# Gated attention and a mixture of experts in one kernel: four probability buffers, reordered loads, waits and table work

## The edit

Six edits. (1) Four `prob` buffers in place of two, so the exponential of tile 2 waits for no turn. (2) SyncE issues the four small loads (biases, gates) ahead of x; ScalarE rounds the two context tiles before it waits for the gates; VectorE takes the statistics of x before the low parts of queries and keys. (3) TensorE's down products of the shared expert wait for the low parts of the hidden chunks piece by piece, the last chunk only ahead of its own products. (4) In the second round the roundings of the shared down weights (`down_hi`, `down_lo`) come earlier. (5) In the last stretch the tables 0 and 1 are filled after the fifth chunk's gate and up products (was: the fourth), and finished after the fifth chunk's hidden product. (6) In the experts `table_values` is moved ahead of the half block's sum.

```diff
@@ -157,7 +157,7 @@
             A.update(
                 attT=[sa(f"attT{i}", [P, KD, L], F32R) for i in range(2)],
                 xlT=[sa(f"xlT{i}", [P, LT, KD, P], F32R) for i in range(2)],
-                prob=[sa(f"prob{i}", [P, L]) for i in range(2)],
+                prob=[sa(f"prob{i}", [P, L]) for i in range(LT)],
                 silu=[sa(f"silu{i}", [P, L]) for i in range(3)],
                 xn=[sa(f"xn{i}", [P, D]) for i in range(2)],
                 routT=sa("routT", [P, KD, 2, E], F32R),
@@ -432,11 +432,11 @@
             sp.dma_start(A["wqk"][:, 1, :], Wk).then_inc(wqk_loaded, 16)
             sp.dma_start(A["rout"], wg_router).then_inc(wqk_loaded, 16)
             load_ctx(0)
-            load_x(0)
             sp.dma_start(A["b_qk"][:, 0:1], bq.rearrange("(d a) -> d a", a=1)).then_inc(small_loaded, 16)
             sp.dma_start(A["b_qk"][:, 1:2], bk.rearrange("(d a) -> d a", a=1)).then_inc(small_loaded, 16)
             sp.dma_start(g_raw[:, 0:1], g_xattn.partition_broadcast(P)).then_inc(small_loaded, 16)
             sp.dma_start(g_raw[:, 1:2], g_ffn.partition_broadcast(P)).then_inc(small_loaded, 16)
+            load_x(0)
             load_shared()
             sp.wait_ge(consts_done, 2)
             for q in range(2):
@@ -722,15 +722,13 @@
 
             def soft(f, mt):
                 act.wait_ge(max_done, f * LT + mt + 1)
-                if mt >= 2:
-                    act.wait_ge(tp_psum, unit(f, f"att{mt - 2}")[0] + 1)
-                act.activation(A["prob"][mt % 2][:], bank[2 + mt % 2][:], ACT.Exp,
+                act.activation(A["prob"][mt][:], bank[2 + mt % 2][:], ACT.Exp,
                                bias=A["neg_max"][:, mt:mt + 1], accum_out=A["psum_row"][:, mt:mt + 1]
                                ).then_inc(exp_done, 1)
 
             def norm_prob(f, mt):
                 act.wait_ge(recip_done, f * LT + mt + 1)
-                act.activation(A["prob"][mt % 2][:], A["prob"][mt % 2][:], ACT.Copy,
+                act.activation(A["prob"][mt][:], A["prob"][mt][:], ACT.Copy,
                                scale=A["r_row"][:, mt:mt + 1]).then_inc(prob_done, 1)
 
             def norm_x2(f, lt):
@@ -765,11 +763,10 @@
                 m = P if i < KS - 1 else HALF
                 act.activation(hT_hi[0:m, i, :], A["silu"][i % 3][0:m, :], ACT.Copy).then_inc(h_hi_done, 1)
 
+            ctx_hi(0, 0)
+            ctx_hi(0, 1)
             act.wait_ge(small_loaded, 16 * 4)
             act.activation(tanh_g[:], g_raw[:], ACT.Tanh).then_inc(tanh_done, 1)
-
-            ctx_hi(0, 0)
-            ctx_hi(0, 1)
             qk_hi_part(0, 0)
             qk_hi_part(0, 1)
             norm_x(0, 0)
@@ -822,8 +819,8 @@
                 if shared:
                     shared_h_hi(r - 1, 3)
                 if first:
-                    down_hi(0)
-                    down_hi(1)
+                    for k in range(4):
+                        down_hi(k)
                 if shared:
                     shared_silu(r - 1, 4)
                 if front:
@@ -831,11 +828,12 @@
                     att_hi(r, 3)
                 if shared:
                     shared_h_hi(r - 1, 4)
+                if first:
+                    for k in range(4, KS):
+                        down_hi(k)
+                if shared:
                     shared_silu(r - 1, 5)
                     shared_h_hi(r - 1, 5)
-                if first:
-                    for k in range(2, KS):
-                        down_hi(k)
                 if r == 0:
                     gate_up_hi(0)
                     gate_up_hi(1)
@@ -1264,9 +1262,9 @@
 
             ctx_lo(0, 0)
             ctx_lo(0, 1)
+            stats_x(0)
             qk_lo_part(0, 0)
             qk_lo_part(0, 1)
-            stats_x(0)
             for r in range(B):
                 shared, first = r > 0, r == 1
                 if shared:
@@ -1316,16 +1314,20 @@
                 att_lo(r, 3)
                 if shared:
                     shared_h_lo(r - 1, 4)
+                    if first:
+                        down_lo(2)
+                        down_lo(3)
                     shared_h(r - 1, 5)
                     shared_h_lo(r - 1, 5)
+                    if first:
+                        down_lo(4)
+                        down_lo(5)
                 else:
                     gate_up_lo(0)
                     gate_up_lo(1)
                     dve.wait_ge(tanh_done, 1)
                 for lt in range(LT):
                     add_attended(r, lt)
-                    if first:
-                        down_lo(2 + lt)
                 if r + 1 < B:
                     ctx_lo(r + 1, 0)
                     ctx_lo(r + 1, 1)
@@ -1358,8 +1360,8 @@
             table_values(1, 1)
             shared_h(last, 3)
             shared_h_lo(last, 3)
+            shared_h(last, 4)
             finish_tables(0)
-            shared_h(last, 4)
             shared_h_lo(last, 4)
             shared_h(last, 5)
             shared_h_lo(last, 5)
@@ -1413,6 +1415,10 @@
                 def weights(p):
                     if left:
                         expert_weight_lo(e + 1, 1 - q, p)
+
+                def next_values():
+                    if not (isinstance(e, int) and e + 4 >= E):
+                        table_values(e + 4, q)
 
                 def body(n):
                     make_eh(0, n)
@@ -1436,6 +1442,7 @@
                     make_pair(n)
                     h_lo(2, n)
                     weights(DOWN)
+                    next_values()
 
                 def four():
                     body(MAIN)
@@ -1448,8 +1455,6 @@
                     pass_event(dve, half_added, e)
 
                 rest_of_expert(dve, e, four, three)
-                if not (isinstance(e, int) and e + 4 >= E):
-                    table_values(e + 4, q)
 
             main_experts(dve, dve_expert)
 
@@ -1520,7 +1525,7 @@
 
             def turn_prob(f, mt):
                 pe.wait_ge(prob_done, f * LT + mt + 1)
-                turn(f, f"att{mt}", [A["prob"][mt % 2][:, c * P:(c + 1) * P] for c in range(KD)])
+                turn(f, f"att{mt}", [A["prob"][mt][:, c * P:(c + 1) * P] for c in range(KD)])
 
             def attend(f, lt):
                 if lt >= 2:
@@ -1572,15 +1577,22 @@
 
             def shared_down(s, lt):
                 cols = slice(lt * P, (lt + 1) * P)
+                if lt >= 2:
+                    pe.wait_ge(shared_added, LT * s + lt - 1)
+                else:
+                    pe.wait_ge(h_done, KS * s + KS - 1)
+                ps = bank[4 + lt % 2]
+                for k in range(KS - 1):
+                    if lt == 0 and k == 0:
+                        pe.wait_ge(h_lo_done, KS * s + KS - 2)
+                        if s == 0:
+                            pe.wait_ge(sw_ready, 2 * KS)
+                    elif lt == 0 and k == KS - 2:
+                        pe.wait_ge(h_lo_done, KS * s + KS - 1)
+                    product(ps[:], [hT_hi[:, k, cols], hT_lo[:, k, cols]], [dn_hi[:, k, :], dn_lo[:, k, :]],
+                            k == 0, False)
                 if lt == 0:
                     pe.wait_ge(h_lo_done, KS * s + KS)
-                    pe.wait_ge(sw_ready, 2 * KS)
-                elif lt >= 2:
-                    pe.wait_ge(shared_added, LT * s + lt - 1)
-                ps = bank[4 + lt % 2]
-                for k in range(KS - 1):
-                    product(ps[:], [hT_hi[:, k, cols], hT_lo[:, k, cols]], [dn_hi[:, k, :], dn_lo[:, k, :]],
-                            k == 0, False)
                 pe.matmul(ps[:], hT_hi[:, KS - 1, cols], dn_hi[:, KS - 1, :], start=False, stop=False)
                 pe.matmul(ps[:], hT_hi[0:HALF, KS - 1, cols], dn_lo[0:HALF, KS - 1, :], start=False, stop=True
                           ).then_inc(down_done, 1)
@@ -1682,11 +1694,10 @@
             logits(B - 1, 3)
             shared_gate_up(B - 1, 0)
             rank_rows()
-            for t in range(1, 4):
+            for t in range(1, 5):
                 shared_gate_up(B - 1, t)
             fill_table(0, 0, 0)
             fill_table(1, 1, 0)
-            shared_gate_up(B - 1, 4)
             shared_gate_up(B - 1, 5)
             shared_down(B - 1, 0)
             shared_down(B - 1, 1)
```

## What the kernel has to compute

```python
x = x + jnp.tanh(g_xattn[0]) * attention(_layernorm(x), ctx)   # B, L, D = 4, 512, 512; ctx 4 x 512 x 256
x = x + jnp.tanh(g_ffn[0]) * _moe_block(_layernorm(x))         # T = B * L = 2048 rows

def attention(logits, feats):            # per batch
    query = feats @ Wq.T + bq            # 512 x 128
    key = feats @ Wk.T + bk
    att = softmax(query @ key.T)         # 512 x 512
    return logits @ att.T

def _moe_block(x2d):                     # T, D, F, E, TOP_K = 2048, 512, 352, 32, 6
    scores = jax.nn.softmax(x2d @ wg_router.T, axis=-1)
    topk_w, topk_idx = jax.lax.top_k(scores, TOP_K)
    topk_w = topk_w / (jnp.sum(topk_w, axis=-1, keepdims=True) + 1e-20)
    # a row's place in its expert: its rank among the rows that chose the expert; C = 768 places
    g = xe @ w_gate; u = xe @ w_up       # xe: the rows of one expert
    ye = (silu(g) * u) @ w_down
    y = sum over a row's experts of ye * topk_w
    sh = jax.nn.silu(x2d @ ws_gate) * (x2d @ ws_up) @ ws_down      # width 2 * F = 704
    return y + sh
```

## Where the time went without the edit

| | |
|---|---|
| time, median of 3 runs | 1125.82 us (1124.72 to 1128.72) |
| the profiled execution: time, span | 1123.7 us, 1122.0 us |
| TensorE matmuls (PE) busy | 1040.7 us (93%) |
| VectorE (DVE) busy | 722.1 us (64%) |
| ScalarE (ACT) busy | 573.0 us (51%) |
| GpSimd (POOL) busy | 448.9 us (40%) |
| mean granted TensorE clock | 0.975 |

### Its profile

How to read it: one execution, slowest core, us unless ns; L and a number is a source line. 1 busy time by engine, 2 the same in 40 slices (tenths; PEclk the granted TensorE clock), 3 DMA queues, 4 the chain that set the end, 5 groups by cost and what they waited for, 6 DMA issues and landing times.

```text
span 1122.0 us, 18094 instructions
## 1 busy us (share of the span) xinstructions
PE 1040.7 (93%) x5657; PEld 903.1 (80%) x5659; DVE 722.1 (64%) x1471; ACT 573.0 (51%) x1040; POOL 448.9 (40%) x422
## 2 busy tenths in 40 slices
PE   4798899998998999999999999999999999999995
PEld 3677677787776888988888888888888888888884
DVE  2556735636474777777777777777777767677551
ACT  2566345354222365555555565565555655556552
POOL 1110200200101164655565656655456545665433
PEclk9789999999998999999999999999999999999998
DMA  8010120100121576777767767777668776677734
GB/s 301 25 57 1 57 75 1 48 28 1 66 87 52 181 196 176 166 176 192 191 158 164 202 174 178 162 173 194 167 173 171 179 203 149 176 166 180 204 64 57
DMA packets 84355, 150.70 MB, mean 134 GB/s; under 512 B 8240, under 2 KB 43312, under 8 KB 84304
## 3 DMA queue, kind: packets, MB, share of 16 engines
q0 software_dynamic: 26000, 61.23, 28.2%
q1 hardware_dynamic: 58304, 88.81, 23.9%
HBM read 113.71 MB, written 36.31 MB: 134 GB/s over the span
## 4 chain that ended last, share of the span: by engine, by line
PE 72%; DVE 11%; ACT 6%; issue 6%; DVEq 2%; DMA 1%; POOL 1%; SPq 0%; ACTq 0%; POOLq 0%
PE bank L1468 19%; PE bank L1469 19%; PE bank L1470 19%; PE bank L1678 5%; PE bank L1724 4%; PE bank L1490 2%; PE bank L1612 1%; DVEq L349 1%; ACT e_full L685 1%; DVE vals L1220 1%; ACT half_lo L895 1%; PE bank L1749 1%; PE bank L1750 1%; DVE vals L1221 1%; DVE attT L1006 1%
## 5 line engine op out<-in xcount | busy, mean ns | idle before, releaser
L571 POOL DMA_INDIRECT out<-ys,add_idx x115 | 245.8, 2137 | 222.9 <-ACT ys L893 197.3
L1468 PE MATMUL bank<-eT,e_full 128*128 128x448 f32 (+1 forms) x512 | 183.6, 359 | 4.0 <-issue 4.0
L1470 PE MATMUL bank<-eT,e_full 128*128 128x448 f32 (+1 forms) x512 | 180.7, 353 | 0.0
L1469 PE MATMUL bank<-eT,e_full 128*128 128x448 f32 (+1 forms) x512 | 180.5, 352 | 0.0
L562 POOL DMA_INDIRECT eg<-xn_rows,idx x128 | 142.2, 1111 | 78.9 <-issue 27.7
L1468 PE MATMUL bank<-e_down,ehT 128*128 128x512 f32 (+1 forms) x288 | 113.9, 395 | 6.7 <-DVE ehT L1406 6.4
L906 ACT ACTIVATE eh<-bank 128x448 f32<-128x448 f32 (+1 forms) x64 | 33.5, 523 | 163.2 <-PE bank L1470 163.2
L1469 PE MATMUL bank<-e_down,ehT 128*128 128x512 f32 (+1 forms) x288 | 112.9, 392 | 0.0
L1470 PE MATMUL bank<-e_down,ehT 128*128 128x512 f32 (+1 forms) x288 | 112.5, 391 | 0.0
L532 POOL TENSOR_SCALAR ve<-mv 128x1 f32<-128x1 f32 (+1 forms) x20 | 5.7, 286 | 255.4 <-DVE mv L1106 227.3
L1468 PEld LDWEIGHTS bank<-eT,e_full 128*128 128x128 f32 x512 | 96.2, 188 | 10.1 <-issue 5.1
(11 more groups left out here) (213 smaller groups left out, 2343.0 us busy)
## 6 DMA issues: line engine op xcount, KB each, us to landing
raw<-in_L_ffn_w_gate SPq DMA_DIRECT2D x32, 704.0 KB, 5.4
raw<-in_L_ffn_w_up SPq DMA_DIRECT2D x32, 704.0 KB, 5.6
raw<-in_L_ffn_w_down SPq DMA_DIRECT2D x32, 512.0 KB, 3.8
raw<-in_L_ffn_w_down SPq DMA_DIRECT2D x32, 192.0 KB, 3.9
x_sb<-in_x SPq DMA_DIRECT2D x4, 1024.0 KB, 8.8
xn_rows<-xn SPq DMA_DIRECT2D x16, 256.0 KB, 2.0
out<-x_sb SPq DMA_DIRECT2D x16, 256.0 KB, 2.0
ctx_sb<-in_ctx SPq DMA_DIRECT2D x4, 512.0 KB, 4.4
```

The source lines that it names most:

```text
L571: pool.indirect_dma_start(out=out_rows, in_=ys[j][0:rows, :], in_offset=None, out_offset=bass.IndirectOffsetOnAxis(ap=add_of(q, j)[0:rows, ...
L1468: pe.matmul(ps, lhs[0], rhs[0], start=start, stop=False)
L1469: pe.matmul(ps, lhs[0], rhs[1], start=False, stop=False)
L1470: return pe.matmul(ps, lhs[1], rhs[0], start=False, stop=stop)
```

## Expected

TensorE was taken to bound the kernel (93% busy), so closed waits count: 5 (start) + 9 (buffers) + 1 (down weights) + 6 (last stretch) + 10 (experts) = 31 us, from 1125.8 to 1095 us, range 1086 to 1106 us.

## On the chip

New time over old: 0.9626, so faster.

| | before | after |
|---|---|---|
| time, median | 1125.27 us (4 runs) | 1083.22 us (1079.59 to 1084.33, 4 runs) |
| span of the profiled execution | 1122.0 us | 1077.9 us |
| ratio, with 95% interval | | 0.9626 (0.9604 to 0.9649) |

A forecast was written before the change was run, and what follows sets the result against it.

The forecast's parts named there:

- Last stretch: Last stretch: another chunk of products ahead of the tables and the piecewise wait close nearly all waits there, 6 us.
- Experts: Experts: table values moved ahead of the half block's sum against 15 waits of together 11.3 us; booked 10 us.
- Second to fourth round: Rounds: four buffers put exponentials under gate and up products, 9 of 17.5 us of waits; earlier down weights 1 us.
- Start: Start: rounding the first context tile before the gate values closes TensorE's 5.8 us wait; x lands later, so 5 us.
- What was feared and did not come: Later half-block sum delays next expert's second gate/up products, about 1.5 us in 15 experts; VectorE limits rounds; ends at 1130 us.

## Looking back

### Why the time fell further than forecast

**The main cause of the measured 42 us** is that TensorE's waits were closed in four places. Undone one at a time in the changed kernel (1083.22 us), the places are worth: the early table values in the experts 13.5 us (1096.76 us), the order of the last stretch 10.9 us (1094.09 us), the four probability buffers 9.9 us (1093.07 us), the start 6.8 us (1089.99 us). These make 41.1 of the 42 us. Each is a difference of medians of four executions that spread by 2 to 7.5 us, so single places are known to within a few us.

**The step that failed** is the price: each place was booked at what TensorE's listed waits there would lose, one us of time for one us of listed wait. The listed waits did fall about as booked, by 5.3 us at the start, 8.5 us in the second to fourth round, 6.7 us in the last stretch and 11.0 us in the experts (together 31.5 us, from 68.0 to 36.5 us; booked 5, 10, 6 and 10 us). But the kernel gained 42 us. A listed wait leaves out the part that lies under the drawn end of the last matmul, the slow matmuls behind it, and, where another engine's chain sets the time, what those matmuls cover of the chain.

- *Last stretch, forecast 6 us, measured 10.4 us (10.9 us by undoing it).* The listed waits (3.9 us for table values, 2.8 us for the last hidden chunk) went to zero. Behind each, the kernel before ran some 3.4 us of matmuls at half clock (granted clock 0.69 and 0.66 in the windows around them; a matmul started every 0.43 us in place of 0.23 us). With matmuls that nobody reads put into these two waits of the old kernel, the waits of the data untouched, the clock stayed at 1.00 and the way to the first down result took 47.3 in place of 50.5 us: 3.2 us of the 10.4 are the clock. The whole kernel did not become measurably faster by it (ratio 0.9994, 0.9981 to 1.0007).
- *Experts, forecast 10 us, measured 13.1 us (13.5 us by undoing it).* The mechanism was right: one-hot and values moved into VectorE's idle time ahead of the half block's sum, and none of the 15 waits is left. Their size was off. VectorE and TensorE of the kernel after, at such an expert:

```profile
571.55 0.60 DVE L1218 TENSOR_TENSOR vals<-in_blk,fixed 128x432 bf16<-128x432 bf16 x1
572.07 0.60 DVE L1219 TENSOR_TENSOR vals<-in_blk,w 128x432 bf16<-128x432 bf16 x1
572.70 0.68 DVE L1450 TENSOR_TENSOR half_sum<-bank,half_lo 64x512 f32<-64x512 f32 x1
```

```profile
573.93 0.34 PE L1475 MATMUL bank<-eT,e_full 128*128 128x384 f32 x1
574.11 0.61 PE L1624 MATMUL bank<-vals,onehot 128*128 128x54 bf16 x16
```

  and TensorE before:

```profile
607.89 0.34 PE L1470 MATMUL bank<-eT,e_full 128*128 128x384 f32 x1
609.27 0.61 PE L1612 MATMUL bank<-vals,onehot 128*128 128x54 bf16 x16 [1.05 <-DVE vals L1221]
```

  A matmul starts 0.17 to 0.18 us after the one before, but is drawn 0.34 us long. The wait is counted from the drawn end (1.05 us); from start to start it is 1.38 us against 0.18 us, so 1.20 us were lost. Added up so over the experts, the gaps ahead of the tables exceed the usual 0.2 us by 13.5 us, where the view lists 11.3 us. The Trainium skill ("Perfetto Trace Analysis", section "Per-instruction lifecycle: what the profiler-reported window actually captures") states that for TensorE the end time is estimated, not observed. The trace agrees, with drawn lengths that are twice the distance of the starts. The small rest is two other waits: the third hidden chunk, 1.5 us more, and the row "issue", 1.2 us less.
- *Second to fourth round, forecast 10 us (9 for four buffers, 1 for down weights), measured 14.8 us in the profiled executions.* Here the listed waits were a poor measure. In the fourth round they shrank by 2.3 us (2.33 + 0.80 to 0.83 us), the round by 4.1 us (47.1 to 43.0 us). The obvious reason, the half clock behind the wait, was tested and is not it: with the wait filled by matmuls that nobody reads and the clock at 1.00, the round of the old kernel still took 47.0 us, and 1.4 us more wait appeared ahead of the attention products. Slow matmuls had hidden a part of the wait for a chain: turn of tile 0, exponentials and scalings on ScalarE, attention tile, then VectorE's mask and weight work. With two buffers put back into the new kernel the round took 47.1 us again, so the buffers are what shortened it; that they do so by taking the exponentials out of this chain is read from the program's order.

  Over the three rounds two buffers in place of four cost 3.5 + 4.1 + 4.1 = 11.7 us, profile against profile, and 9.9 us by the medians. The difference is in part the clock: the profiled execution of the new kernel was a lucky one. Two kernels with the same rounds took 250.1 and 250.5 us where it took 245.9 us, with half-clock stretches on the second round's attention products and in the third round, at places where TensorE bounds; the third round took 44.6 us with its stretch and 43.0 us without. So some 4 us of the 14.8 us are not sure to come in every execution. Of the 3.1 us beside the buffers, 1.6 us is this third round's stretch, which the kernel before had as well (at 155 us). The last 1.5 us or so fit the down weights that come earlier; TensorE's wait for them in the kernel before is gone:

```profile
PE bank L1468 <- DVE dn_lo L1028: 2.1, 1, 2.1
```

  This edit was not run by itself. The piecewise waits ahead of the down products, the other edit that reaches into these rounds, gave nothing there: without them the rounds took 246.0 us.

**Start, forecast 5 us, measured 6.2 us (6.8 us by undoing it):** right as to the context tile, whose wait fell from 5.8 to 1.4 us. The rest is made of parts that the forecast did not name. With the statistics of x moved ahead, the wait for the first normalised tile (4.2 us) went too. In return VectorE idles 3.8 us until x lands at 14.4 us, the low parts of queries and keys stand behind these statistics, and TensorE's wait for them rose from 1.6 to 2.8 us; a new wait of 1.3 us came ahead of the first turn of the probabilities.

**What was feared and did not come:** the half block's sum ends later relative to its products, but no wait of TensorE for a scaled block appeared; the wait for the third hidden chunk (`ehT`) in eight experts rose from 6.4 to 7.9 us in total. VectorE became the limit in one place, as the forecast allowed: ahead of the attention products of the second round the wait rose from 2.8 to 3.4 us. And the first round's wait for the attention tile was not closed at all (3.7 before, 3.9 us after): there ScalarE works through rounding, normalising, exponentials and scalings without a pause from 25 to 30 us, and the buffer was not what it waited for.

**The range** was too narrow on the fast side for the same reason: the slow matmuls and the distance of the starts could both be read ahead of the result, in the trace of the kernel before, but nothing in the sum stood for them.

### What to carry to other kernels

Price a wait of TensorE from the start of the last matmul before it to the start of the first one after it, less the usual distance. Where TensorE bounds, add half the time of the slow matmuls behind it: a stretch of 3.4 us cost 1.6 us here. Where another engine's chain bounds, the listed wait is too small in another way: slow or filling matmuls hide a part of it, so count the chain's own length, from the event that starts it to the product that needs it. A wait can be tested for its clock cost by filling it with matmuls that nobody reads; here that gave 3.2 us back in one stretch and nothing in a round that a chain bounds; in two other rounds a half-clock stretch came on the attention products instead, where TensorE bounds, and one of them lost 2.3 us. And compare the profiled execution with the median before its stretches are taken as the gain: here it was 3.6 us faster, and the same rounds took 4 us more in two other kernels.

### What the runs showed of the hardware

The granted clock fell to its lower level (1.2 GHz) behind waits as short as 2.3 us, but not behind every one: after a wait of 2.2 us (279 us, old kernel with filled waits) the matmuls kept full speed, and at 155 us of the kernel before the clock fell with no listed wait ahead. The same wait can go either way: ahead of the second round's attention products TensorE waited 3.4 to 3.5 us in the kernel after and in three of the changed kernels; in two of these four kernels it kept full speed behind the wait, in the other two the clock was at the lower level for 6.8 us, from 0.9 to 1.1 us ahead of the wait's end on. The Trainium skill ("TensorE: Matmul & The Clock Gate", section "What's actually happening") has the gate follow how busy the array has been, between 1.2 and 2.4 GHz; the traces agree with the two levels.
